# Four edits in one step: row-tiled triangle scores, a reordered projection stage with two transposed buffers, v split out of PSUM, and v's two parts joined into one matmul

### What is the reference?

```python
# triangle layer
q, k, v1, v2 = ((x_in @ W).reshape(B, N, N, H, d_k) for W in (Wq, Wk, Wv1, Wv2))
scores = jnp.einsum('bilhd,bljhd->biljh', q, k) / np.sqrt(d_k)
att = jax.nn.softmax(scores, axis=2)
out = jnp.einsum('biljh,bilhd,bljhd->bijhd', att, v1, v2)
h = _layer_norm(x_in + out.reshape(B, N, N, E) @ Wo, ...)
h = _layer_norm(relu(h @ W1 + b1) @ W2 + b2 + h, ...)
# global layer: attention of all 4096 rows of an image
xn = (x - mean) * rsqrt(var + 1e-3) * ln_gamma + ln_beta
q, k, v = xn @ w_q + b_q, xn @ w_k + b_k, xn @ w_v + b_v
attn = softmax(q @ k.T / 16)
out = xn + (attn @ v) @ w_p + b_p
```

### What was edited?

Three places of the kernel are edited.

1. **Score stage.** `q_diag`, its clearing on POOL and its four copies go; DVE makes one copy `qT` (128x512). The scores become 32 matmuls of 32 rows by 64 columns of the array, each streaming 64 columns, placed by `tile_position` on row block `D*r` and column half `N*t`, the four row blocks into four banks. The scores' banks are now 4 to 7, and bank 4 is also `v2`'s, so `v2` of group g waits for the copy of the scores of g-1, and the scores of g wait for the copy of `v2` of g.
2. **Group stage.** `xnT` gets a second buffer; PE's order becomes q, k, transposes of g+1, v; q and k have semaphores of their own; statistics run two groups ahead; `v_sum` goes: DVE makes `v_high` and `v_low` directly from PSUM, and POOL makes `k_low` only.
3. **Tile stage.** `v_high` and `v_low` lie side by side in `v_parts`; one matmul of 512 columns multiplies pT_high by both, a second of 256 columns adds pT_low by v_high. The two halves of the output are joined by a second addition on DVE.

```diff
@@ score stage
-                s_psum = psum[:, 6:8, :].rearrange("p a n -> p (a n)")
+                s_psum = psum[:, 4:8, 0:E]
...
-                            pe.wait_ge(s["v2_copy"], after(g - 1))
+                            pe.wait_ge(s["scores_copy"], after(g - 1))
                             for a in range(2):
...
-                            pe.wait_ge(s["q0_copy"], after(g))
-                            pe.wait_ge(s["q1_copy"], after(g))
-                            pe.wait_ge(s["scores_copy"], after(g - 1))
+                            pe.wait_ge(s["q_copy"], after(g))
+                            pe.wait_ge(s["v2_copy"], after(g))
                             for l in range(4):
-                                for t in range(2):
-                                    mm = nc.tensor.matmul(s_psum[N * t:N * t + N, l * R * N:(l + 1) * R * N],
-                                                          kT[g.slot][:, t, l * N:l * N + N],
-                                                          q_diag[g.slot][:, t, l].rearrange("p r i -> p (r i)"),
-                                                          start=True, stop=True)
+                                for r in range(R):
+                                    for t in range(2):
+                                        rows = slice(D * r, D * r + D)
+                                        mm = nc.tensor.matmul(s_psum[N * t:N * t + N, r, l * N:l * N + N],
+                                                              kT[g.slot][rows, t, l * N:l * N + N],
+                                                              qT[g.slot][rows, t, l * N:l * N + N],
+                                                              start=True, stop=True, tile_position=(D * r, N * t))
...
@@ group stage, DVE
                         if now:
-                            dve.wait_ge(s["v_mm"], after(g))
-                            dve.wait_ge(s["v_low"], after(g - 1))
-                            nc.vector.tensor_copy(v_sum, psum[:, 6:8, :].rearrange("p a (t c) -> p (a t) c", c=E)
-                                                  ).then_inc(s["v_sum"], 1)
                             dve.wait_ge(s["k_sum"], after(g, KC))
                             high_part(nc.vector, k_high[:, :, keys], k_sum).then_inc(s["k_high"], 1)
-                            dve.wait_ge(s["v_sum"], after(g))
-                            high_part(nc.vector, v_high[:, tiles, :], v_sum).then_inc(s["v_high"], 1)
+                            dve.wait_ge(s["v_mm"], after(g))
+                            v_psum = psum[:, 6:8, :].rearrange("p a (t c) -> p (a t) c", c=E)
+                            high_part(nc.vector, v_high[:, tiles, :], v_psum).then_inc(s["v_high"], 1)
+                            dve.wait_ge(s["v_high"], after(g))
+                            nc.vector.tensor_tensor(v_low[:, tiles, :], v_psum, v_high[:, tiles, :].bitcast(F32), ALU.subtract
+                                                    ).then_inc(s["v_low"], 1)
@@ tile stage, PE
-                                    for at_, (p_part, v_part) in enumerate(((pT_high, v_high), (pT_high, v_low), (pT_low, v_high))):
-                                        mm = nc.tensor.matmul(psum[:, O[n.slot], 0:E],
-                                                              p_part[:, c % PT_SLOTS, t * P:t * P + P], v_part[:, kt, :],
-                                                              start=(kt == 0 and at_ == 0), stop=(kt == KT - 1 and at_ == 2))
+                                    nc.tensor.matmul(psum[:, O[n.slot], :],
+                                                     pT_high[:, c % PT_SLOTS, t * P:t * P + P], v_parts[:, kt, :],
+                                                     start=(kt == 0), stop=False, skip_group_check=True)
+                                    mm = nc.tensor.matmul(psum[:, O[n.slot], 0:E],
+                                                          pT_low[:, c % PT_SLOTS, t * P:t * P + P], v_high[:, kt, :],
+                                                          start=False, stop=(kt == KT - 1), skip_group_check=True)
@@ tile stage, DVE
                             nc.vector.scalar_tensor_tensor(y[prv.slot], psum[:, O[prv.slot], 0:E], inv[prv.slot], xn_bp[prv.slot],
+                                                           ALU.mult, ALU.add).then_inc(s["y_part"], 1)
+                            dve.wait_ge(s["y_part"], after(prv))
+                            nc.vector.scalar_tensor_tensor(y[prv.slot], psum[:, O[prv.slot], E:2 * E], inv[prv.slot], y[prv.slot],
                                                            ALU.mult, ALU.add).then_inc(s["y_ready"], 1)
```

More of the change, by code:

```diff
@@ L1045, in _ @@
                         for u in range(2):
+                            load(Step(half + i, 2 + u), i * 2 + 2 + u)
                             store(Step(half + i, u), i * 2 + u)
[L1047 removed]
                     for g in (G - 2, G - 1):
@@ L1128, in _, with project, body @@
                 def _(pe):
-                    def body(g, i, ahead, now):
+                    def project(to, wt, g):
+                        for m in range(KC):
+                            for k in range(KC):
+                                mm = nc.tensor.matmul(psum[:, to + m, :], wt[:, k, m * P:m * P + P], xnT[g.slot][:, k, :],
+                                                      start=(k == 0), stop=(k == KC - 1))
+                        return mm
+                    def body(g, i, norms, ahead, now):
                         if now:
@@ L1154, in body @@
                             mm.then_inc(s["xT_mm"], 1)
+                        if now:
+                            pe.wait_ge(s["v_low"], after(g - 1))
+                            for t in range(T4):
+                                for k in range(KC):
+                                    mm = nc.tensor.matmul(psum[:, 6 + t // 2, (t % 2) * E:(t % 2 + 1) * E],
+                                                          xnT[g.slot][:, k, t * P:t * P + P], wv[:, k, :],
+                                                          start=(k == 0), stop=(k == KC - 1))
+                            mm.then_inc(s["v_mm"], 1)
                     group_steps(pe, body)
@@ L1159, in _, with body @@
                 def _(act):
-                    def body(g, i, ahead, now):
+                    def body(g, i, norms, ahead, now):
                         if now:
-                            act.wait_ge(s["xT_mm"], after(g))
-                            act.wait_ge(s["v_mm"], after(g - 1))
-                            for k in range(KC):
-                                nc.scalar.activation(xnT[:, k, :], psum[:, k, :], ACT.Copy).then_inc(s["xT_copy"], 1)
-                        if ahead:
-                            act.wait_ge(s["variance"], after(g + 1))
-                            nc.scalar.activation(root, variance, ACT.Sqrt).then_inc(s["root"], 1)
-                        if now:
-                            act.wait_ge(s["qk_mm"], after(g))
+                            act.wait_ge(s["q_mm"], after(g))
                             act.wait_ge(q_stored[(g - 2).slot], slot_after(g - 2, KC))
@@ L1174, in body @@
                                                      bias=bq[:, k:k + 1]).then_inc(s["q_copy"], 1)
+                        if norms:
+                            act.wait_ge(s["variance"], after(g + 2))
+                            nc.scalar.activation(root, variance, ACT.Sqrt).then_inc(s["root"], 1)
+                        if now:
+                            act.wait_ge(s["k_mm"], after(g))
                             act.wait_ge(s["k_low"], after(g - 1))
@@ L1178, in body @@
                                                      bias=bk[:, k:k + 1]).then_inc(s["k_sum"], 1)
+                        if ahead:
+                            act.wait_ge(s["xT_mm"], after(g + 1))
+                            act.wait_ge(s["v_mm"], after(g - 1))
+                            for k in range(KC):
+                                nc.scalar.activation(xnT[(g + 1).slot][:, k, :], psum[:, k, :], ACT.Copy).then_inc(s["xT_copy"], 1)
                     group_steps(act, body)
```

96 lines of the change are left out of this document (30 added, 66 removed).

### What does the profiler show before the change?

How to read it: one execution, slowest core, us unless ns; L and a number is a source line. 1 busy time by engine, 2 the same in 40 slices (tenths; PEclk the granted TensorE clock), 3 DMA queues, 4 the chain that set the end, 5 groups by cost and what they waited for, 6 DMA issues and landing times. The chain is left out here.

```text
span 5064.2 us, 210976 instructions
## 1 busy us (share of the span) xinstructions
PE 4728.5 (93%) x87632; PEld 4058.7 (80%) x87632; DVE 3492.4 (69%) x5701; ACT 2552.9 (50%) x6424; POOL 2224.7 (44%) x1165
## 2 busy tenths in 40 slices
PE   8999989999968999999789999998899989899967
PEld 6788867888845999999569999997788867788866
DVE  3788854888834666666546666664688864888866
ACT  5666646666613333333223333334667646676633
POOL 0699951999933000000320000000599960899930
PEclk9999999999978999999899999999999999999988
DMA  3000021000021000000110000002000012000012
GB/s 90 19 23 24 24 61 47 22 24 24 23 66 61 13 16 16 16 16 13 65 48 16 16 16 13 15 13 79 27 23 23 24 45 63 23 24 24 23 56 87
DMA packets 190089, 166.72 MB, mean 33 GB/s; under 512 B 26576, under 2 KB 184784, under 8 KB 189904
## 3 DMA queue, kind: packets, MB, share of 16 engines
q1 hardware_dynamic: 189904, 164.14, 10.8%
HBM read 113.74 MB, written 50.33 MB: 32 GB/s over the span
## 5 line engine op out<-in xcount | busy, mean ns | idle before, releaser
L860 POOL TENSOR_TENSOR tri_work<-tri_v,tri_work 128x1024 f32<-128x1024 f32 x768 | 1801.3, 2375 | 159.8 <-PE tri_psum L605 159.3
L779 DVE TENSOR_TENSOR tri_work<-tri_v,tri_psum 128x1024 f32<-128x1024 f32 x1280 | 1507.4, 1218 | 214.7 <-PE tri_psum L605 195.1
L605 PE MATMUL tri_psum<-tri_work 128*32 128x64 f32 x65536 | 1106.4, 221 | 36.9 <-issue 15.0
L605 PEld LDWEIGHTS tri_psum<-tri_work 128*32 128x32 f32 x65536 | 966.5, 110 | 192.0 <-issue 101.4
L1295 ACT ACTIVATE global_work<-global_psum 128x512 f32<-128x512 f32 x512 | 305.6, 597 | 1013.2 <-PE global_psum L1256 1013.2
L1370 POOL TENSOR_TENSOR global_work<-global_work,global_bp 128x256 f32<-128x256 f32 x64 | 46.7, 749 | 1576.1 <-DVE global_work L1327 1568.7
L1333 DVE TENSOR_REDUCE global_work<-global_work 128x1 f32<-128x512 f32 x512 | 348.9, 682 | 470.2 <-ACT global_work L1295 470.2
L1276 PE MATMUL global_psum<-global_v_high,global_pT_high 128*128 128x256 f32 x2048 | 610.8, 298 | 3.5 <-DVE global_pT_low L1351 3.5
L1276 PE MATMUL global_psum<-global_v_high,global_pT_low 128*128 128x256 f32 x2048 | 577.8, 282 | 0.0
L1276 PE MATMUL global_psum<-global_v_low,global_pT_high 128*128 128x256 f32 x2048 | 577.3, 282 | 0.0
L1256 PE MATMUL global_psum<-global_k_high,global_q_high 128*128 128x512 f32 x1024 | 422.0, 412 | 24.4 <-DVE global_q_low L1313 21.6
(11 more groups left out here) (140 smaller groups left out, 7831.2 us busy)
## 6 DMA issues: line engine op xcount, KB each, us to landing
tri_work<-in_x SPq DMA_DIRECT2D x192, 128.0 KB, 2.1
tri_work<-x SPq DMA_DIRECT2D x192, 128.0 KB, 2.0
x<-tri_work SPq DMA_DIRECT2D x128, 128.0 KB, 1.7
tri_work<-in_x SPq DMA_DIRECT2D x128, 64.0 KB, 2.2
global_work<-x SPq DMA_DIRECT2D x16, 512.0 KB, 4.2
xn<-global_work SPq DMA_DIRECT2D x16, 512.0 KB, 3.0
qT<-global_work SPq DMA_DIRECT2D x32, 256.0 KB, 2.1
global_work<-qT SPq DMA_DIRECT2D x64, 128.0 KB, 2.2
```

The lines of the kernel that those rows point to most:

```text
L605: mm = nc.tensor.matmul(psum[32 * g:32 * g + 32, OW, region * N:region * N + N], v1_diag[:, c * 32:c * 32 + 32], src[:, at_ * N:at_ * N + ...
L779: nc.vector.tensor_tensor(prod_d[k % 2].rearrange("p (d j) -> p d j", d=CU), v2[:, c:c + CU, :], psum[:, A[n.slot], (c // D) * N:(c // D + ...
L860: nc.gpsimd.tensor_tensor(prod_p[k % 2].rearrange("p (d j) -> p d j", d=CU), v2[:, c:c + CU, :], a_sb[n.slot][:, h * N:(h + 1) * N].unsque ...
```

### What were the times without the change?

| what | value |
|---|---|
| median of 3 runs (lowest, highest) | 5062.19 us (5062.12, 5074.29) |
| the profiled execution | 5065.89 us, span 5064.2 us |
| busy: PE, PEld, DVE, ACT, POOL | 93%, 80%, 69%, 50%, 44% of the span |
| mean granted TensorE clock | 0.966 of full speed |
| 11 to 149 us (first score stage) | PE busy 132.66 of 138.00 us |
| 1465 to 1597 us (first group stage) | PE busy 103.42 of 132.00 us, clock 0.86 |
| 1597 to 2470 us (first tile stage) | PE busy 848.63 of 873.00 us, clock 0.98 |

### What was expected?

TensorE's own time and waits were taken as the bound. Score stage 44 + 3, group stage 59 and tile stage 11 make 117 us from 5065.89: 4949, as median 4945; own range 4930 to 4958, wider range 4926 to 4984.

### Did it help?

The kernel now needs 1.6% less time.

The changed kernel took 4984.64 us (median of four runs, 4978.26 to 4989.83) against 5064.70 for the kernel before on the same chip: ratio 0.9835, 95% interval 0.9822 to 0.9847. That is 80 us less, where 117 were forecast (the sum less 3.7 gives 4945). The time lies 0.6 us above the end of the range 4926 to 4984; as a ratio it lies just inside (0.9835 against 4984 / 5062.19 = 0.9846), since the kernel before took 2.5 us more here than where the forecast started. The forecast's own range, 4930 to 4958, is missed by 27 us, and no rival gives this time either: four at a time says 4967, two 5022. The profiled execution took 4989.83 us with a span of 4988.1, 76 less than the profiled one of before.

What follows compares the result with a forecast made beforehand.

Steps and rivals of the forecast that it cites:

- four at a time: Rival, score stage: only four row-tiled score records overlap, X is 1.05, steady gain 25 us, total 4967 us; chance 22%.
- two: Rival, score stage: only two score records overlap, X is 1.9, score stage loses 30 us, total 5022 us; chance 10%.
- Group stage, -59: Group stage: eight groups take 91.5 instead of 116.61 us, and 4.4 less follows the last projection; 59 us for two images.
- Each q projection begins after ACT's copy of the transposes, 1.45 to 1.49 us of idle time: Group stage before the change: TensorE idles this long ahead of each q; v placed in between would cover the copy.
- After such a pause q takes 5.80: Group stage before the change: after the pause q takes 5.80 us against k's 3.44, at granted clock 0.50.
- DVE as the bound: Rival, group stage: DVE stalls beside POOL make a group 12.3 us, 14 us lost in all, total 4959; chance 12%.
- Tile stage, -11: Tile stage: two matmuls instead of three save 12 us over 2048 key blocks, DVE's second addition costs 0.5 twice; net 11.
- Score stage, -47: Score stage: a steady-state gain of 44 us plus 3 us at the ends of the four stages.
- 56 x (1.49 - 0.7) = 44: Score stage, steady state: each of 56 periods gains 1.49 - X, with X taken as 0.7; 44 us.
- X: Score stage: time from first score record to the transposes behind it, 1.88 us before, 0.7 forecast with eight at a time.
- without that queue 1.66 us is free: Score stage, first group: without the q copies queued ahead of DVE's transposes copy, 1.66 us is gained per stage.
- X + 1.32: Score stage: `v2` can start this long after the scores began, instead of X + 0.93, losing 0.39 us per group.

Runs made afterwards that it cites:

- e8: The changed kernel with the group stage's v projection back ahead of the next group's transposes, all else the same: 5005.18 us, ratio 0.9889 to the kernel before.
- e1: The kernel before with the score stage's edits alone, group and tile stage as before: 5048.98 us, ratio 0.9962 to the kernel before.
- e3: The changed kernel with ACT's scores copy in two instructions, `v2` waiting only for the first bank: 4963.71 us, ratio 0.9799 to the kernel before.
- e6: The changed kernel with weight transfers behind the loads, scores copy in two, and the score stage's 16 groups written out without loop: 4937.45 us, ratio 0.9752 to before.
- e9: The changed kernel with weights behind loads, scores copy in two, no score-stage loop, and the last group's `v2` in another bank: 4923.17 us, ratio 0.9722 to before.
- e11: As e9, with the score matmuls ordered group member, column tile, row block, so row blocks change fastest: 4922.88 us, ratio 0.9723 to the kernel before.
- e2: The changed kernel with the 17 weight transfers issued behind the loads of groups 2 and 3: 4968.99 us, ratio 0.9807 to the kernel before.
- e10: The kernel before with the group and tile stage edits alone, score stage as before: 4994.12 us, ratio 0.9861 to the kernel before.
- e4: The changed kernel with the score matmuls ordered so that each row block is finished before the next: 5021.18 us, ratio 0.9903 to the kernel before.

### Why was the forecast right in two stages and wrong in one?

**Group stage, -59: right in the sum, wrong in one reason.** 90.75 us against 91.5, and 60.3 in all. "Each q projection begins after ACT's copy of the transposes, 1.45 to 1.49 us of idle time" holds for every second group only; the others wait 1.17. "After such a pause q takes 5.80" put the low clock down to the wait for ACT's copy; e8 shows that this wait alone costs its 1.2 us and no clock. I had read only every second group. The sum came out all the same because the edit takes away both waits, which was luck.

**DVE as the bound: did not come.** DVE was held up, as that rival said; timeline of the changed kernel:
```profile
1533.83 2.35 POOL L1078 TENSOR_TENSOR global_work<-global_work,global_gamma 128x1024 f32<-128x1024 f32 x1 [3.58 <-DVE global_work L1053]
1534.53 2.20 DVE L169 CAST global_k_high<-global_work 128x1024 f32 x1 [0.86 <-ACT global_work L1152]
...
1545.68 0.69 DVE L169 CAST global_k_high<-global_work 128x1024 fp32r<-128x1024 f32 x1 [5.52 <-ACT global_work L1152]
```
The same cast takes 2.20 beside POOL's multiplication and 0.69 without. But DVE is busy for 51.96 of 79.76 us, and no wait of TensorE ends with it.

**Tile stage, -11: right.** -11.5, and +1.5 at the ends, 1 forecast. That the second addition makes these 1.5 us is not shown; the same stretch lasts 73.3 in e1, which has no second addition, and 74.9 to 76.8 in the others.

**Score stage, -47: the step that failed, term by term.** By the medians 37 us are missing, by the profiled executions 41: 32 of them here, the other 9 in the stretch that no edit touches.
- "56 x (1.49 - 0.7) = 44": X was 0.90, and the 0.2 us cost 56 x 0.2 = 11. The mechanism was right for half of the records. In the trace the first 32 start in rounds of eight, 0.007 apart within a round. The second round starts 0.107 us after the first, the next two 0.058 after the one before, little more than the 0.0555 that a record streams: eight tiles at once. From the first start to the 32nd it is 0.27 us. From the 33rd to the 64th it is 0.40, where four rounds would need some 0.22: one step of 0.058, the others 0.004 to 0.017. The same split stands in e3, e6, e9 and e11. So the allowance of 0.25 over the 0.44 of perfect overlap was too small; it is 0.46, and most of the difference lies in the second half. Why that half is slower no run shows. Four at a time would have been 1.05.
- "without that queue 1.66 us is free" in the first groups: it was, and the transposes of group 2 then came to loads that stood behind 9 us of weight transfers on SyncE's queue. The sum has no term for that; e2 puts it at 15 us. I asked what a faster group triggers on the engines, but not what it meets on the transfer queue.
- The tail cost 5.9 us and not 3.6: X stands in it twice, 1.6 us in four stages, and in the first two stages the last scores, behind a wait of 2.59, take 1.28 us, at a granted clock of 0.50 in the first.
- The pair stage starts more slowly after it, 3 us more in four stages (its first 16 matmuls take 3.54 us in the first stage, before 3.13). The forecast has nothing for it, and only part is the edit's: e10, with the score stage of before, has 35.8 us in this stretch where the profile of before has 34.1.

11 + 15 + 2 + 3 = 31, of the 32 that these terms lack.

The new wait ahead of `v2` was forecast with the right size (X + 1.32, measured X + 1.30); what was not forecast is that in every second group the turn of the loop, until then hidden behind 1.88 us of scores, takes its place (e3, e6), 0.46 us for 0.39, so that the change itself lost hardly anything by it.

**The rule on record spacing.** The Trainium skill (TensorE: Matmul & The Clock Gate, section "Wait — 56ns, not 53.3ns?") says that starts do not come closer than about 25 ns; by that figure an estimate for 64 records is 1.6 us. They passed in 0.90, with starts 0.007 us apart in the first half, so on different tiles the rule does not hold here.

### What carries over to other kernels?

When a stage gets faster, follow its loads too: read on the queue what stands ahead of the next transfer, since work that a slow stage covered (here weight transfers, and the turn of a loop) comes to the surface. Row-tiled matmuls with few rows gain if neighbours in the order go round all tiles, though here not by their full number: 1.88 us on two column halves became 0.90 on eight tiles. Read both of two alternating groups before a slow clock is put down to one wait.

### What did the runs show of the hardware?

- Records on different tiles start close together: the 64 score records of 32 rows by 64 columns pass in 0.90 us, 0.70 of it from the first start to the last in the trace, 0.011 a record, and within a round of eight 0.007.
- The turn of a loop on TensorE costs 0.19 to 0.57 us ahead of its first matmul behind 0.90 us of score records (e3), at most 0.27 behind 1.49 (e4), and nothing that shows behind 1.88 (before). The 16 groups without a loop showed no such pause (e6).
- The pause for DMA in the head of the stage (2.89 us) cost the clock, that of 1.2 us in e8 did not. The length of a pause alone does not tell: in the first stage's tail `v2` follows a pause of 1.11 us at a granted clock of 1.00 in the changed kernel, and one of 1.12 us at 0.54 in e4. Windows of the changed kernel over group 2's transposes and the `v2` behind them (length, PE, PEld, DVE, ACT, POOL, granted clock, DMA):
```profile
31.67:33.43 1.76, 1.76 (x9) 1.76 (x9) 0.00 (x0) 0.00 (x0) 0.00 (x0) 0.50 0.51 146
33.43:35.91 2.48, 2.48 (x9) 2.09 (x9) 2.20 (x3) 0.60 (x1) 0.00 (x0) 0.69 0.35 88
```
The clock is at its lower level, 1.2 GHz, through the transposes and for part of `v2`.
